# A GNN layer and a mixture of experts on one core: the node features loaded as 96 rows, and they and the two edge rows read from a source in eight groups

## The edit

x comes in as 96 rows, without the 32 rows of padding, and goes to the first 96 partitions of its tile. Its source in HBM is laid out as eight groups of 12 rows, each followed by a gap of 128 elements that isn't read. The two edge rows are loaded by two transfers in place of one, each from a source in eight groups with the same gap, and the wait for them counts to 32. The layout is made on the host, as the padding was.

```diff
--- before.py
+++ after.py
@@ -58,6 +58,8 @@
 STRIPS = ((0, 256), (256, 384), (384, 512))
 PIECES = ((0, 0, 2), (0, 2, 4), (1, 0, 4), (2, 0, 2), (2, 2, 4))
 LAST = E - 1
+LOW = 8
+GAP = 128
 QUAD = W1C // 2
 EPS = 1e-5
 FAR = -1e30
@@ -290,7 +292,7 @@
 
         @block.sync
         def _(sp_):
-            sp_.dma_start(x_s[:, :], x_d).then_inc(x_in, 16)
+            sp_.dma_start(x, x_d[:, 0:N * D // LOW].rearrange("a (b n) -> a b n", n=D)).then_inc(x_in, 16)
             for g, n in GNN_MOVES:
                 if g >= SLOTS_GNN:
                     sp_.wait_ge(gnn_used, g - SLOTS_GNN + n)
@@ -390,7 +392,8 @@
 
         @block.scalar
         def _(act):
-            act.dma_start(rows_i, rows_d).then_inc(rows_in, 16)
+            for r in range(2):
+                act.dma_start(rows_i[r:r + 1, :], rows_d[r, :, 0:EDGES // LOW]).then_inc(rows_in, 16)
             act.dma_start(small[:, 0:4 + 6 * KT + KT * E], small_d).then_inc(small_in, 16)
             act.dma_start(bo_row, bo_d).then_inc(bo_in, 16)
 
@@ -562,7 +565,7 @@
             step(ts(sp[:, 3, :], etw[:, :], 0.0, None, ALU.max))
 
 
-            dve.wait_ge(rows_in, 16)
+            dve.wait_ge(rows_in, 32)
             nc.vector.tensor_copy(rows16, rows_i).then_inc(rows_ready, 1)
             dve.wait_ge(cols_in, 16)
             step(nc.vector.tensor_copy(cols[:, :, :], cols_i))
@@ -1108,6 +1111,11 @@
     return w.transpose(0, 1, 3, 2, 4).reshape(e, u, p, c * n)
 
 
+def _groups(a):
+
+    return np.pad(a, ((0, 0),) * (a.ndim - 1) + ((0, GAP),))
+
+
 def _layout(a):
 
     w = {k: np.asarray(v) for k, v in a.items()}
@@ -1118,8 +1126,8 @@
     w1 = w["L0_ffn_w1"].reshape(E, UNITS, UF, KT, P).transpose(0, 1, 3, 4, 2)
     w2 = w["L0_ffn_w2"].reshape(E, 2, HALF, UNITS, 4, CT, P).transpose(0, 3, 1, 5, 6, 4, 2)
     return {
-        "x": np.pad(w["x"], ((0, P - N), (0, 0))),
-        "rows": edges[0:2],
+        "x": _groups(w["x"].reshape(LOW, -1)),
+        "rows": _groups(edges[0:2].reshape(2, LOW, -1)),
         "cols": np.pad(edges.reshape(3, EC, N).transpose(2, 0, 1), ((0, P - N), (0, 0), (0, 0))),
         "small": np.concatenate([
             np.broadcast_to(g["edge_type_weights"].reshape(1, 4), (P, 4)), colb.reshape(P, 6 * KT),
```

## The program it belongs to

```python
# x: 96 x 1024 f32; src, dst, edge_type: 3168 int32
def gnn(x, edge_index, edge_type, ...):
    q = x @ wq.T + bq;  k = x @ wk.T + bk;  v = x @ wv.T + bv
    q2, k2, v2 = heads(q @ wiq.T + biq), heads(k @ wik.T + bik), heads(v @ wiv.T + biv)   # 16 heads of 64
    mask = build_mask(edge_index, edge_type, softplus(edge_type_weights))                 # 96 x 96
    attn = softmax(einsum('hnd,hmd->hnm', q2, k2) / 8 + mask[None])
    return rows(einsum('hnm,hmd->hnd', attn, v2)) @ wo.T + bo

def moe(x, gate_w, w1, w2):          # 8 experts, hidden width 4096, two experts per token
    combine = softmax of the two highest gate logits of each token, 0 for the other experts
    for e in range(8):
        out += combine[..., e, None] * (relu(x @ w1[e].T) @ w2[e].T)
    return out

x = x + gnn(layernorm(x), stack([src, dst]), edge_type, ...)
x = x + moe(layernorm(x), gate_w, w1, w2)
```

## Baseline

| | before |
|---|---|
| median of 3 runs | 703.36 us (702.14 to 709.12) |
| profiled execution, its own time | 702.26 us |
| its span in the trace | 700.4 us |
| mean granted clock of TensorE | 0.808 of full speed |
| busy: PE, PEld, DVE, ACT, POOL | 447.9, 167.8, 97.2, 53.1, 4.5 us |
| DMA | 299.17 MB, mean 427 GB/s over the span |
| queue of the x and weight loads (q1) | 298.67 MB in 9120 packets |
| chain that ended last | DMA 61%, PE 34%, DVE 3%, issue 1% |

### Profiler output for the unedited kernel

How to read it: one execution, slowest core, us unless ns; L and a number is a source line. 1 busy time by engine, 2 the same in 40 slices (tenths; PEclk the granted TensorE clock), 3 DMA queues, 4 the chain that set the end, 5 groups by cost and what they waited for, 6 DMA issues and landing times.

```text
span 700.4 us, 7980 instructions
## 1 busy us (share of the span) xinstructions
PE 447.9 (64%) x3586; PEld 167.8 (24%) x3586; DVE 97.2 (14%) x240; ACT 53.1 (8%) x128; POOL 4.5 (1%) x10
## 2 busy tenths in 40 slices
PE   5999978981566655565456656565455556665466
PEld 2565645230112111121112111121112111211112
DVE  8905824100000000000000000000000000000000
ACT  3222410000000000000000000000000000000001
POOL 2000000000000000000000000000000000000000
PEclk9999996996677787787777767778777777877799
DMA  9999999999999999999999999999999999999997
GB/s 373 434 418 440 423 433 424 436 446 430 438 428 430 431 442 430 430 434 438 430 434 430 442 427 438 427 434 438 427 434 438 438 427 434 430 445 427 416 413 296
DMA packets 9435, 299.17 MB, mean 427 GB/s; under 512 B 1203, under 2 KB 1491, under 8 KB 1988
## 3 DMA queue, kind: packets, MB, share of 16 engines
q1 hardware_dynamic: 9120, 298.67, 99.1%
q10 hardware_dynamic: 262, 0.14, 0.1%
q0 software_dynamic: 32, 0.05, 0.0%
HBM read 298.46 MB, written 0.39 MB: 427 GB/s over the span
## 4 chain that ended last, share of the span: by engine, by line
DMA 61%; PE 34%; DVE 3%; issue 1%; ACT 0%; DVEq 0%
DMA ring<-in_w 57%; PE bank L1072 18%; PE bank L840 6%; DMA ring<-in_w_end 4%; PE bank L843 3%; PE bank L1058 2%; PE bank L1034 1%; PE bank L852 1%; DMA x_s<-in_x 1%; PE bank L967 1%; PE bank L956 0%; PE bank L859 0%; DVE stat L516 0%; DVE smx L645 0%; DVE ring L647 0%
## 5 line engine op out<-in xcount | busy, mean ns | idle before, releaser
L1034 PE MATMUL bank<-ring,xT 128*32 128x512 f32 x1024 | 145.0, 729 | 103.9 <-DMA ring<-in_w 103.5
L1072 PE MATMUL bank<-ring,qk 128*32 128x512 f32 x960 | 136.3, 718 | 103.4 <-DMA ring<-in_w 102.5
L1034 PEld LDWEIGHTS bank<-ring,xT 128*32 128x32 f32 x1024 | 35.4, 131 | 211.9 <-DMA ring<-in_w 115.5
L1072 PEld LDWEIGHTS bank<-ring,qk 128*32 128x32 f32 x960 | 34.8, 129 | 192.5 <-issue 189.3
L840 PE MATMUL bank<-ring,qk 128*32 128x256 f32 (+1 forms) x384 | 42.5, 486 | 0.8 <-DVE qk L669 0.6
L843 PE MATMUL bank<-ring,qk 128*32 128x256 f32 x192 | 42.5, 380 | 0.0
L796 DVE COPY qk<-bank 128x512 f32<-128x512 f32 x14 | 9.7, 692 | 235.1 <-PE bank L1046 235.1
L1058 PE MATMUL bank<-x_s,sc 128*96 128x512 f32 x62 | 34.1, 631 | 12.2 <-DVE x_s L807 11.4
L807 DVE COPY x_s<-bank 128x512 f32<-128x512 f32 x14 | 9.7, 692 | 225.7 <-PE bank L1072 225.7
L477 ACT ACTIVATE qk<-bank 128x512 f32<-128x512 f32 x16 | 9.6, 597 | 337.8 <-PE bank L1034 337.8
L840 PE MATMUL bank<-ring,xT 128*32 128x512 f32 (+1 forms) x288 | 33.4, 501 | 0.6 <-ACT xT L407 0.6
(11 more groups left out here) (189 smaller groups left out, 182.6 us busy)
## 6 DMA issues: line engine op xcount, KB each, us to landing
ring<-in_w SPq DMA_DIRECT2D x8, 4096.0 KB, 25.5
ring<-in_gnn_w SPq DMA_DIRECT2D x6, 2048.0 KB, 28.8
ring<-in_gnn_w SPq DMA_DIRECT2D x3, 4096.0 KB, 30.6
ring<-in_w SPq DMA_DIRECT2D x4, 2048.0 KB, 20.6
ring<-in_gnn_w SPq DMA_DIRECT2D x4, 1024.0 KB, 9.6
ring<-in_w SPq DMA_DIRECT2D x4, 1024.0 KB, 21.6
ring<-in_w_end SPq DMA_DIRECT2D x3, 1024.0 KB, 27.3
ring<-in_w_end SPq DMA_DIRECT2D x2, 512.0 KB, 27.9
```

The costliest lines, as they stand in the source:

```text
L1034: last = mm(ps_h[SLOTS * j:SLOTS * (j + 1), :], xg[:, k, :], w[:, HALF * j:HALF * (j + 1)], start=(k == 0), stop=(k == W1C - 1))
L1072: last = mm(ps_y[d][SLOTS * j:SLOTS * (j + 1), :], h_T[:, P * c + SLOTS * j:P * c + SLOTS * (j + 1)], w[:, j, :], start=(c == 0), stop=(c ...
```

## Measured

The edit hardly moved the run time (+0.27%).

The changed kernel is slower, by little: 704.42 us median of 14 runs (703.92 to 704.93) against 702.28 us for the kernel before in 14 runs. The ratio is 1.0027, with a 95% interval from 1.0017 to 1.0037. The medians lie 2.1 us apart, the two profiled executions 2.0 us (704.22 and 702.26 us; spans 702.4 and 700.4 us).

What follows compares the result with a forecast made beforehand. The prediction took DMA traffic to bound the kernel throughout. Leaning to the high eight engines finishing last (up to 1.2 us earlier) over the low eight or all alike (0.6 to 0.7 later), it forecast 703.36 less 0.7, 702.7 us; range 700.8 to 705.2.

Steps and rivals of the forecast that it cites:

- the wrong sign: Whole kernel: forecast 0.7 us less than 703.36 us; chances 0.02 faster by over 1%, 0.95 within 1%, 0.03 slower.
- What bounds the kernel: Whole kernel: bound by DMA traffic from first to last, 16 engines busy at 433 GB/s between 140 and 660 us.
- the change acts where the engines are full: Kernel start: the busy share is already 1.05 between 3 and 4 us, so the engines are full there too.
- Bytes saved: Load of x: 512 to 384 KB; 128 KB less at 433 GB/s is 0.3 us of all engines' time.
- Which engines are late, and what the others gain: Kernel end: the engines finishing last decide; some are about 1 us behind the mean, with a lean to the high eight.
- the high eight: Engines that no longer carry x: 1.2 us less to do; if they finish last, the end comes up to 1.2 us earlier.
- its two branches: Kernel end: up to 1.2 us earlier if the high eight are late; 0.6 to 0.7 us later otherwise.
- Delay of the carriers: Load of x: 48 KB instead of 32 on each low engine, 0.6 us more, plus 0.1 us for edge rows.
- The other branch of the prediction: Kernel end: if the low eight or all alike finish last, the end comes 0.6 to 0.7 us later.
- the low eight: Engines that carry x after the change: 0.6 us more to do, and 0.1 us for their part of the edge rows.
- A slower stream: Weight stream: moved input arrays cost 0.2% of its rate (1.4 us); with 0.7 us for late low engines, 705.5 us.
- The range: Whole kernel: 700.8 to 705.2 us, mostly the spread of repeated runs, which lay between 702.14 and 709.12 us.

## Review

### Why the prediction had the wrong sign

**Main cause of the measured outcome.** The kernel became 2.1 us slower (ratio 1.0027, 1.0017 to 1.0037) because x, ahead of the weights in the queue, is carried by eight of the 16 DMA engines, and these carriers start on their weights late, 1.93 us later in the mean than the carriers of x did before. Every load of weights needs all 16 engines (it has 16 completions), and they stream at 433 GB/s with a busy share of 1.00 between 140 and 660 us, so a late engine gets nothing back: the last engine's part of the last load landed 1.96 us later. With x alone in eight groups the kernel took 703.60 us, with the same statement and 16 groups 702.33 us, against 702.25 us before; with the whole change but x in 16 groups it took 702.70 us against 702.33 us.

**What bounds the kernel: right.** The prediction put the whole time on the DMA engines and none on the chain's head. That held: with eight vector instructions ahead of the first use of x, TensorE began its first projection at 11.95 instead of 9.49 us, and the time was 702.24 us against 702.33 us. Only at the very start was it wrong that the change acts where the engines are full: between 2 and 4 us the DMA share fell from 0.84 and 1.05 to 0.42 and 0.76. The chain of waits opens with the load of x (3.99 us before, 6.16 us after) and invites the other reading; but the weights of the first part have 16 slots, and the loads run on while TensorE is late (4 MB had been moved at 13.64 us in both).

**Bytes saved: too small to see.** The sum had 0.3 us for 128 KB less. With x as 96 plain rows the ratio was 0.9999 (0.9990 to 1.0008).

**Which engines are late, and what the others gain: the step that failed.** The prediction read the tail of the DMA share (0.94, 0.62, 0.26) as some engines being 1 us behind and leaned to the high eight, which would get 1.2 us less to do, on the ground that other small transfers and instruction fetches must sit somewhere. No row showed where they sit, and no row gives the 0.7 us of gain that it took between its two branches (1.2 us less, 0.6 to 0.7 us more). The runs show two things in its place. First, the engines without x gained nothing: the first packet of weights came at 3.68 us instead of 3.21, so they stood idle, and the early half of the engines finished its part of the first load at 7.45 to 7.77 us, where all 16 had finished at 6.64 to 7.69. Second, the carriers of x had no slack to spend: 1.53 us of delay on them (x alone in eight groups) cost 1.35 us, and 1.93 us (the whole change) cost 2.14. A tail says that engines end unevenly, not which: the completions of one load lie 1.05 us apart at the start and 3.78 us at the end in the kernel before, so the unevenness grows along the stream.

**Delay of the carriers: too small.** The other branch of the prediction, in which the low eight are the late ones or all are alike, had the right sign, with 0.6 to 0.7 us from bytes alone: 48 KB per engine instead of 32 at 27 GB/s. The trace has the carriers free at 5.43 us in the mean instead of 3.50, 1.93 us later. One missing part is the start: the first packet of x came at 2.52 us instead of 1.75, 0.77 us later, a term that the prediction left at nothing. With x alone in groups it came at 2.32 us, so 0.57 us go with the form of x, whose issue took 0.90 us instead of 0.40, and 0.20 us with the edge rows. The other is the carrying itself: from the first packet to the mean completion it took 2.91 us instead of 1.75, 1.16 us more and not 0.6, as 48 KB in 2.91 us are about 17 GB/s per engine and not 27.

**A slower stream: not seen.** The prediction's way to 705.5 us added 1.4 us for input arrays that lie elsewhere and disturb the weights. No run shows such a term: the stream keeps 433 GB/s from 140 to 660 us, and x as 96 plain rows left the time as it was.

**The range held 704.42 us by its width.** It reached from 700.8 to 705.2 us for the spread of the three runs before, and it was laid around a base of 703.36 us; 14 runs of the kernel before have a median of 702.28 us. From that base the forecast means 701.6 us: 0.7 us less was forecast, and 2.1 us more was measured.

**Why the later start costs with eight carriers and not with 16.** With 16 groups the first packet is also late, at 2.19 us, but each engine then carries 24 KB and not 32, and all are free only 0.23 us later in the mean (3.73 us). With eight, the half that carries x has twice that, and the other half has nothing to do until the first packets of weights come, at 4.09 us: the DMA share was 0.39 from 2 to 3 us and 0.66 from 3 to 4 with x alone in eight groups, 0.72 and 1.17 with 16. What those engines are ahead of the others later is no gain for the load, which is complete only with its last engine.

**Number of engines.** In the changed kernel's profile the x and weight queue lost 40 packets: 32 rows of padding and eight of the 16 completion writes of x. The Trainium skill, "DMA: Bandwidth & Descriptors", section "Why a DMA increments its semaphore by 16 and not by 1", has the rule: a transfer uses the largest number of engines up to 16 that divides the slowest dimension of both sides, here 8 for 96 and 8, and on queues of this kind the lowest-numbered engines. The count of eight agrees; that they are the lowest no trace here shows.

**What stays open.** Edge rows and x changed together cost 0.7 us more than the two alone add up to (2.14 against 1.35 and 0.10 us), with intervals of 0.6 to 0.7 us to either side of each. In the single traces, the carriers were free 0.40 us later than with x alone in eight groups, and the last load landed 0.45 us later. In the whole change the first packets of the edge rows came from 2.24 us on and those of x at 2.52 us; whether these packets or the longer issues on ScalarE hold x back wasn't isolated.

### What to carry to other kernels

In a kernel that streams at the full rate of its DMA engines, a transfer ahead of the stream costs what it takes on its busiest engine, not its length in the chain of waits and not its bytes over all engines: give its outermost dimension a size that spreads it over all 16. The Trainium skill, "DMA: Bandwidth & Descriptors", section "Rules for kernel authors", advises under "Use all 16 engines" an outermost dimension whose size is a multiple of 16. Here 16 groups instead of eight gave back 1.27 us. Before work is moved from some engines to others, look at the completions of single loads: a mean share over all engines doesn't tell how far the last one is behind, and an engine that is relieved gains nothing if its next work isn't there yet.

### What the runs showed of the hardware

- A source in groups makes the issue itself longer: SyncE's issue of x took 0.40 us as 128 rows and 0.38 us as 96 rows, 0.72 us in 16 groups and 0.90 us in eight, and the first packet came at 1.75, 1.75, 2.19 and 2.32 us.
- ScalarE's two issues of the edge rows took 1.93 us together where the single one took 0.55 us. The small operands behind them were issued at 2.69 us instead of 1.30 us. Here it cost nothing.
- A start that is late by 1.3 us after 0.25 MB is still 1.5 us late after 290 MB (677.67 instead of 676.15 us): nothing in the stream evens it out.
- One late engine may be enough. In the profiled execution with the edge rows in groups and x as before, 15 engines had landed their parts of the first load by 7.20 us and one at 8.02 us; the last load ended 0.78 us later than in the kernel before (697.39 us), and this execution took 703.02 us where the median of its kernel is 702.35 us. It is a single execution.
